# Sampling stage: columns and coordinates of two fields in one DMA, edges stored a pair later, signs and shares stored from SyncE

**Trace summary.** How to read it: one execution, slowest core, us unless ns; L and a number is a source line. 1 busy time by engine, 2 the same in 40 slices (tenths; PEclk the granted TensorE clock), 3 DMA queues, 4 the chain that set the end, 5 groups by cost and what they waited for, 6 DMA issues and landing times. The chain is left out here.

```text
span 4076.9 us, 40828 instructions; the slowest of 8 cores (4007.0 to 4076.9 us)
## 1 busy us (share of the span) xinstructions
PE 2708.2 (66%) x15312; PEld 1216.2 (30%) x15312; DVE 1494.8 (37%) x2472; ACT 953.0 (23%) x1864; POOL 815.8 (20%) x841
## 2 busy tenths in 40 slices
PE   3999998798994333442441877777775556655669
PEld 2788886683441111111110111111111111111112
DVE  7465655440001000000323544444443444434442
ACT  6212121222220000000011433333332333322320
POOL 3101111101000000000211433333332323333332
PEclk9999999898896667676766888888887778777889
DMA  3101011538686886776993222222222222222212
GB/s 89 37 29 47 29 37 47 175 114 244 234 271 146 146 123 108 110 124 84 141 146 121 89 97 99 97 98 99 97 98 95 93 96 95 92 91 93 98 65 66
DMA packets 299260, 434.12 MB, mean 106 GB/s; under 512 B 110148, under 2 KB 193624, under 8 KB 295992
## 3 DMA queue, kind: packets, MB, share of 16 engines
q1 hardware_dynamic: 229048, 319.90, 26.8%
q10 hardware_dynamic: 62848, 89.34, 12.2%
q0 software_dynamic: 7168, 22.26, 1.7%
HBM read 371.45 MB, written 55.79 MB: 105 GB/s over the span
## 5 line engine op out<-in xcount | busy, mean ns | idle before, releaser
L1924 DVE SCALAR_TENSOR_TENSOR smp_picked<-ready_picks,ready_column,smp_line 128x512 f32<-128x512 bf16 x1024 | 709.0, 744 | 866.5 <-PE smp_line L1822 795.9
L1822 PE MATMUL smp_line<-smp_near,smp_columns 64*64 64x512 f32 x4096 | 618.3, 677 | 515.4 <-POOL smp_near L1992 495.3
L1883 ACT ACTIVATE smp_away<-smp_t 128x512 int32<-128x512 f32 x1024 | 556.1, 595 | 1063.7 <-PE smp_t L1783 696.6
L1992 POOL TENSOR_SCALAR smp_near<-smp_away 128x1024 f32<-128x1024 int32 (+1 forms) x544 | 547.4, 1010 | 521.9 <-ACT smp_away L1883 450.7
L294 PE MATMUL att_proj<-feats_coarse,att_w_coarse 128*128 128x512 f32 x768 | 306.3, 399 | 19.0 <-POOL att_w_fine L480 19.0
L1063 PE MATMUL exp_acc<-window_w,window_mix 128*128 128x512 f32 x256 | 146.8, 739 | 251.6 <-DVE exp_mixed L1078 222.3
L1822 PEld LDWEIGHTS smp_line<-smp_near,smp_columns 64*64 64x64 f32 x4096 | 116.6, 141 | 630.9 <-issue 591.3
L1832 PE MATMUL smp_value_ps<-smp_picked,ready_fold 128*32 128x512 f32 x2048 | 304.1, 669 | 1.0 <-DVE smp_picked L1924 1.0
L296 PE MATMUL att_proj<-feats_fine,att_w_coarse 128*128 128x512 f32 x768 | 300.4, 391 | 0.0
L295 PE MATMUL att_proj<-feats_coarse,att_w_fine 128*128 128x512 f32 x768 | 300.1, 391 | 0.0
L1783 PE MATMUL smp_t<-ready_coords,ready_spread 64*128 64x512 bf16 x1024 | 208.7, 404 | 116.3 <-PEq L37 63.3
(11 more groups left out here) (218 smaller groups left out, 2720.0 us busy)
## 6 DMA issues: line engine op xcount, KB each, us to landing
ready_picks<-picks SPq DMA_DIRECT2D x256, 512.0 KB
win_slots<-in_Wv_w_dram SPq DMA_DIRECT2D x64, 1024.0 KB
exp_w<-in_Wout_w_dram ACTq DMA_DIRECT2D x16, 2048.0 KB
window_w<-in_Wout_w_dram ACTq DMA_DIRECT2D x14, 2048.0 KB
attended<-exp_y SPq DMA_DIRECT2D x128, 66.0 KB, 15.8
off_x_in<-attended SPq DMA_DIRECT2D x8, 1056.0 KB
ln_x<-in_tokens_dram SPq DMA_DIRECT2D x16, 512.0 KB
w_ring<-in_Wqk_p_dram SPq DMA_DIRECT2D x16, 512.0 KB
```

Source lines behind the costliest of these rows:

```text
L1822: last = pe.matmul(lines[i][half * SIDE:(half + 1) * SIDE, :], columns[slot][d, :], by[d, half, :], start=True, stop=True)
L1883: act.activation(to[:, half, :], t[:], ACT.Abs, scale=ONE).then_inc(away_done, 1)
L1924: dve.scalar_tensor_tensor(picked[(PAIR * tile + i) % (2 * GROUP)][:].rearrange("p (r x) -> p r x", r=PHASES), picks[m][:, i, :].rearrange ...
L1992: pool.tensor_scalar(to, by, -1.0 / ONE, 1.0, ALU.mult, ALU.add).then_inc(near_done, 1)
```

**Old kernel.**

| what | us |
|---|---|
| time, median of 3 runs | 4072.2 (4054.47 to 4093.07) |
| profiled execution, its own time | 4078.66 |
| its span on the slowest core (all cores 4007.0 to 4076.9) | 4076.9 |
| PE busy | 2708.2 (66%) |
| DVE busy | 1494.8 (37%) |
| ACT busy | 953.0 (23%) |
| POOL busy | 815.8 (20%) |

**Computes.**

```python
def _L1_conv_ref(x, W_ref, b_ref, W_ws, b_ws):
    BS, C, H, W, K = (4, 16, 96, 96, 3)
    KE = K * K; M = (KE - 1) // 2; P = K // 2
    def _grid_sample_zeros(feat, xn, yn):
        B, Cc, Hh, Ww = feat.shape
        ix = ((xn + 1.0) * Ww - 1.0) * 0.5
        iy = ((yn + 1.0) * Hh - 1.0) * 0.5
        ...
        return g(y0i, x0i) * (1 - wy) * (1 - wx) + g(y0i, x1i) * (1 - wy) * wx + g(y1i, x0i) * wy * (1 - wx) + g(y1i, x1i) * wy * wx
    B, Cc, Hh, Ww = x.shape
    off = jax.lax.conv_general_dilated(x, W_ref, (1, 1), ((P, P), (P, P)), dimension_numbers=('NCHW', 'OIHW', 'NCHW')) + b_ref[None, :, None, None]
    off = off.transpose(0, 2, 3, 1).reshape(B, Hh, Ww, Cc, M, 2)
    sym = 2.0 * (K // 2) - off
    zeros = jnp.zeros((B, Hh, Ww, Cc, 1, 2), x.dtype)
    offs = jnp.concatenate([off, zeros, sym], axis=-2)
    base = jnp.stack(jnp.broadcast_arrays(gh[:, None], gw[None, :]), axis=-1)   # gh, gw: linspace(0, 1)
    coords = offs + base[None, :, :, None, None, :]
    samp = _grid_sample_zeros(x, coords[..., 0], coords[..., 1])
    scr = samp.transpose(3, 4, 0, 1, 2).reshape(B, Hh, Ww, Cc, KE)
    out = jnp.einsum('bhwck,ck->bhwc', scr, W_ws) + b_ws
    return out.transpose(0, 3, 1, 2) + x
```

**Change tried.** The column numbers move into `planes`, beside the coordinates, so one store carries five planes. A column load now has 32 lanes as its outermost dimension, and both images and two fields in one transfer; coordinates too are loaded for two fields at once, so the tiles hold two fields and are released two at a time. `store_edges` runs one body later, and the terms' load waits for the samples of one whole channel rather than for all pairs before. In `offset_planes`, signs and shares are stored by SyncE with a semaphore of their own.

```diff
 # offset_planes
-        STORES = 16 * (SPANS * (1 + PARITIES) + 2 * PHASES + 2)
+        STORES, SHARED = 16 * (SPANS + 2), 16 * 2 * PHASES
+            def store_shares(g):
+                s, images = g % SLOTS, slice(g * IMAGES, (g + 1) * IMAGES)
+                sp.wait_ge(share_done, (g + 1) * UNITS)
+                for r in range(PHASES):
+                    for to, src in ((coords.signs, out[s][r:FULL:PHASES, SIGN_AT, :]), (coords.shares, share_out[s][r:FULL:PHASES, :])):
+                        sp.dma_start(to[images].rearrange("b f (n r x) -> (b f) n r x", n=CHUNKS, r=PHASES)[:, :, r],
+                                     src.rearrange("p (n x) -> p n x", n=CHUNKS)).then_inc(shared[s], 16)
             for g in range(GROUPS):
                 load(g)
+                if g >= IN_SLOTS:
+                    store_shares(g - IN_SLOTS)
...
                 for h in range(SPANS):
                     act.dma_start(coords.planes[:, h, images].rearrange("v b f (r x) -> (b f r) v x", r=PHASES),
-                                  out[s][:, 0:PARTS, h * COLS:(h + 1) * COLS]).then_inc(stored[s], 16)
-                    for t in range(PARITIES):
-                        act.dma_start(coords.picks[images, :, h, t].rearrange("b f (r x) -> (b f) r x", r=PHASES),
-                                      out[s][:, PICKS_AT + t, h * COLS:(h + 1) * COLS]).then_inc(stored[s], 16)
-                for r in range(PHASES):
-                    for to, src in ((coords.signs, out[s][r:FULL:PHASES, SIGN_AT, :]), (coords.shares, share_out[s][r:FULL:PHASES, :])):
-                        act.dma_start(to[images].rearrange("b f (n r x) -> (b f) n r x", n=CHUNKS, r=PHASES)[:, :, r],
-                                      src.rearrange("p (n x) -> p n x", n=CHUNKS)).then_inc(stored[s], 16)
+                                  out[s][:, 0:SIGN_AT, h * COLS:(h + 1) * COLS]).then_inc(stored[s], 16)
 # Coordinates, Ready
-        self.planes = dram("planes", (PARTS, SPANS, BATCH, FIELDS, SPAN_PIX), BF16)
-        self.picks = dram("picks", (BATCH, FIELDS, SPANS, PARITIES, SPAN_PIX), BF16)
+        self.planes = dram("planes", (SIGN_AT, SPANS, BATCH, FIELDS, SPAN_PIX), BF16)
...
-        self.coords = [sb(f"coords{m}", [FULL, SPAN_PIX], BF16) for m in range(FIELD)]
-        self.picks = [sb(f"picks{m}", [FULL, PAIR, SPAN_PIX], BF16) for m in range(FIELD)]
+        self.coords = [sb(f"coords{t}", [FULL, LOADED, SPAN_PIX], BF16) for t in range(FIELD // LOADED)]
+        self.picks = [sb(f"picks{t}", [FULL, PAIR, LOADED, SPAN_PIX], BF16) for t in range(FIELD // LOADED)]
...
-    def picks_of(self, q, m, at):
+    def picks_of(self, q, t, at):
         b, c = images(q)
-        return [(self.picks[m][:, i, :], at.picks[b.start + i, c * FIELD + m].rearrange("h t x -> (h t) x").unsqueeze(1)
-                 .broadcast_to([SPANS * PARITIES, SIDE // PARITIES, SPAN_PIX])) for i in range(PAIR)]
+        fields = slice(c * FIELD + t * LOADED, c * FIELD + (t + 1) * LOADED)
+        columns = SIDE // PARITIES
+        return [(self.picks[t][h * SIDE + v * columns:h * SIDE + (v + 1) * columns],
+                 at.planes[PICKS_AT + v, h, b, fields].unsqueeze(0).broadcast_to([columns, PAIR, LOADED, SPAN_PIX]))
+                for h in range(SPANS) for v in range(PARITIES)]
 # sample_and_weigh, SyncE
+            def reload(q, t):
+                last = q * STEPS + SEQ.index((t + 1) * LOADED * SPAN_TILES - 1)
+                sp.wait_ge(spread_done, last + 1)
+                load(ready.coords_of(q + 1, t, at), coords_loaded[t])
+                sp.wait_ge(picked_done, (last + 1) * PAIR)
+                load(ready.picks_of(q + 1, t, at), picks_loaded[t])
+
             def body(q, slot, before, after, unit):
+                if q > 1:
+                    store_edges(q - 2)
                 if unit is not None:
 
                     since(sp, y_done, unit - 1)
-                    samples_written(q - 1)
+                    samples_written(IN_C)
                     load_unit(unit, 1 - slot)
...
-                for m in range(FIELD):
-                    if m == FIELD - 1:
-                        if before:
-                            store_values(q - 1)
-                        store_centre(q)
-                    if after:
-
-                        last = q * STEPS + SEQ.index((m + 1) * SPAN_TILES - 1)
-                        sp.wait_ge(spread_done, last + 1)
-                        load(ready.coords_of(q + 1, m, at), coords_loaded[m])
-                        sp.wait_ge(picked_done, (last + 1) * PAIR)
-                        load(ready.picks_of(q + 1, m, at), picks_loaded[m])
+                if after:
+                    reload(q, 0)
                 if before:
-                    store_edges(q - 1)
+                    store_values(q - 1)
+                store_centre(q)
+                if after:
+                    reload(q, 1)
```

More of the change, by code:

```diff
@@ L1182, in offset_planes @@
         edge_link, edge_done = sem("edge_link"), sem("edge_done")
-        stored = [sem(f"stored{s}") for s in range(SLOTS)]
+        stored, shared = ([sem(f"{n}{s}") for s in range(SLOTS)] for n in ("stored", "shared"))
         block = ctx.enter_context(nc.Block())
@@ L1228, in _ @@
                     sp.wait_ge(stored[0], STORES)
+                    sp.wait_ge(shared[0], SHARED)
                     for to, src in ready.of_pair(0, own, coords):
@@ L1231, in _ @@
                         loads += 1
+            for g in range(GROUPS - IN_SLOTS, GROUPS):
+                store_shares(g)
+            for s in range(SLOTS):
+                sp.wait_ge(shared[s], len(range(s, GROUPS, SLOTS)) * SHARED)
             sp.wait_ge(ready_loaded, loads * 16)
@@ L1266, in distance @@
                     since(act, stored[slot(n)], g // SLOTS * STORES)
+                    since(act, shared[slot(n)], g // SLOTS * SHARED)
                     c = SIDE
@@ L1290, in store @@
                 act.wait_ge(odd_done, (g + 1) * UNITS)
-                act.wait_ge(share_done, (g + 1) * UNITS)
                 act.wait_ge(edge_done, g + 1)
@@ L1450 @@
 PER_SPAN = SPAN_TILES // 2
+LOADED = 2
 USED = FOLD_GROUPS * SPANS
@@ L1509, in __init__ @@
         self.mixed_image = sb("mixed_image", [FULL, OWN, SIDE // 8 + 2, PAD])
-        halves = [t[:].bitcast(F32) for t in (*self.coords, *self.edge_coords)]
+        halves = [*(t[:].rearrange("p m x -> p (m x)").bitcast(F32) for t in self.coords), *(t[:].bitcast(F32) for t in self.edge_coords)]
         zeros = [*halves, self.spread[:].rearrange("p e n -> p (e n)").bitcast(F32), self.sums[:], self.mixed_image[:]]
@@ L1516, in image_of, with coords_of @@
         return [(self.image[q % 2][:], own[q * PAIR:(q + 1) * PAIR, 1:1 + SIDE, 1:1 + SIDE])]
-    def coords_of(self, q, m, at):
+    def coords_of(self, q, t, at):
         b, c = images(q)
-        return [(self.coords[m][h * XROW:h * XROW + DATA, :], at.planes[:, h, b, c * FIELD + m]) for h in range(SPANS)]
-    def picks_of(self, q, m, at):
+        fields = slice(c * FIELD + t * LOADED, c * FIELD + (t + 1) * LOADED)
+        return [(self.coords[t][h * XROW:h * XROW + DATA], at.planes[0:PARTS, h, b, fields]) for h in range(SPANS)]
+    def picks_of(self, q, t, at):
         b, c = images(q)
-        return [(self.picks[m][:, i, :], at.picks[b.start + i, c * FIELD + m].rearrange("h t x -> (h t) x").unsqueeze(1)
-                 .broadcast_to([SPANS * PARITIES, SIDE // PARITIES, SPAN_PIX])) for i in range(PAIR)]
+        fields = slice(c * FIELD + t * LOADED, c * FIELD + (t + 1) * LOADED)
+        columns = SIDE // PARITIES
+        return [(self.picks[t][h * SIDE + v * columns:h * SIDE + (v + 1) * columns],
+                 at.planes[PICKS_AT + v, h, b, fields].unsqueeze(0).broadcast_to([columns, PAIR, LOADED, SPAN_PIX]))
+                for h in range(SPANS) for v in range(PARITIES)]
     def edges_of(self, q, at):
@@ L1548, in of_pair @@
     def of_pair(self, q, own, at):
-        return [load for m in range(FIELD) for load in (*self.coords_of(q, m, at), *self.picks_of(q, m, at))] + [
+        return [load for t in range(FIELD // LOADED) for load in (*self.coords_of(q, t, at), *self.picks_of(q, t, at))] + [
             *self.edges_of(q, at), *self.image_of(q, own)]
     def loads(self, ins):
-        for_rows = [(t[row + DATA:row + ROWS_, :], ins["base_rows"][0, :, 0:SPAN_PIX])
-                    for t in self.coords for row in (0, XROW)]
+        for_rows = [(t[row + DATA:row + ROWS_, m, :], ins["base_rows"][0, :, 0:SPAN_PIX])
+                    for t in self.coords for m in range(LOADED) for row in (0, XROW)]
         for_edges = [(t[row + DATA:row + ROWS_, m * SIDE:(m + 1) * SIDE], ins["base_rows"][axis, :, 0:SIDE])
@@ L1628, in sample_and_weigh @@
         value_ps = ps("value_ps", [FULL, COLS])
-        coords_loaded = [sem(f"coords_loaded{m}") for m in range(FIELD)]
-        picks_loaded = [sem(f"picks_loaded{m}") for m in range(FIELD)]
```

(31 more changed lines are left out.)

**Estimate beforehand.** Sampling was taken as bound by column loads on about four of sixteen DMA engines. Savings of 552 us in 31 pairs and perhaps 30 us in offsets and first load gave 4072 - 582 = 3490 us, range 3380 to 3610.

**Effect.** The edit saved 13.3% of the run time.

| what | before | after |
|---|---|---|
| median of the runs made together, us | 4067.8 | 3546.9 |
| ratio (95% interval) | | 0.8667 (0.8633 to 0.8700) |
| span of the profiled execution, slowest core | 4076.9 | 3513.6 |
| from the first to the last centre copy, 31 pairs | 1682.1 | 1182.5 |
| one pair | 54.3 | 38.1 |

521 us went by the medians, 542 by the ratio; 3490 had been forecast, with a range of 3380 to 3610.

What follows compares the result with a forecast made beforehand.

Steps and rivals of the forecast that it cites:

- The cause: Sampling stage: the old column load keeps about four of sixteen DMA engines busy; 32 lanes outermost spread it over all sixteen.
- The path: Sampling stage: slow column loads delay the image load, GpSimd idles 14.05 us, TensorE waits; afterwards TensorE is what is left.
- The size of a pair: Sampling stage: a pair falls from 54.3 to 36.5 us, which over 31 pairs saves 552 us.
- few us for waits: Sampling pair: the remainder of 36.5 us beside about 31 us of large matmuls and 2 us for edge, centre and join.
- The rate: Column loads: 4 MB a pair take about 11 us on sixteen engines, about 44 us on four at some 23 GB/s each.
- The offsets and the first load: Offsets stage and the first pair's 4 MB load: perhaps 30 us more gain, with fewer stores for ScalarE to issue.
- The strongest way to end slower: Column loads: no spread, two fields land in 22 us, pairs wait 2 to 3 us longer, about 4150 us; slower: 0.03.

**Why the prediction was right, and by how much its parts missed.**

The forecast was 3490 us (3380 to 3610), 582 us less than before; the changed kernel took 3546.9 us, and by the ratio of 0.8667 it gained 542 us. Two kinds of pairs are told apart below: in the last 15 of the 32 pairs of the sampling stage GpSimd also multiplies stored samples by their weights, the terms, for which SyncE issues one more load of 288 KB.

**The cause.** The forecast said that the columns' loads bound the sampling stage, since their four outermost rows kept four of sixteen DMA engines busy, and that 32 lanes outermost would spread them over all. That is what happened, and it is the main cause of the gain. With only the column load of the old kernel changed, from two DMAs a field with four rows outermost to four with 32 lanes outermost, the time fell from 4049 to 3472 and 3481 us, the mean DMA share in sampling rose from 0.26 to 0.64 and a pair went from 54.3 to 36.6 us. With everything changed but the column load and the place where its numbers are stored, the share stayed at 0.26, a pair took 56.3 us and the kernel 4091 us. With the changed kernel's column loads cut into loads of eight lanes the share stayed at 0.45, under a half, and the kernel took 4053 us. The Trainium skill states this rule in "DMA: Bandwidth & Descriptors", section "Why a DMA increments its semaphore by 16 and not by 1": the number of engines is the largest one up to 16 that divides the slowest dimension on both sides. By that rule the old load (4 rows against 128 partitions) has 4 engines, the eight lanes 8 and the new load 16; the shares of 0.26, 0.45 and 0.68 in the traces are in line with it, with the other transfers on top and pauses within. The traces give the mean over sixteen engines, not each engine's own share.

**The path.** The forecast followed the wait from the columns through the image load behind them (14 us of GpSimd a pair) to TensorE, and said that TensorE would be left as the bound, with a higher granted clock. In pairs without terms this holds: TensorE is busy 379 of 400 us at a granted clock of 0.98 (286 us at 0.83 before), and the wait for the image is gone. In pairs with terms it does not: in a stretch of them TensorE is busy 313 of 400 us, and GpSimd's wait for the terms' load holds the pair.

**The size of a pair.** It had been put at 36.5 us and is 38.1 us; this is the term that was mis-sized, 31 x 1.65 = 51 us less gain in sampling than forecast, where the whole kernel by the ratio is 40 us short. The mean hides two errors that partly cancel. A pair without terms takes 32.6 us, less than forecast: TensorE is busy for 0.95 x 32.6 = 31 us of it, where 33 us had been put down, and under 2 us of waits are left instead of 3.5. A pair with terms takes 44.0 us: the "few us for waits" had no room for GpSimd's 11.3 us of waiting for the terms' load. The forecast had said that storing the edges a pair later frees the terms; it took away SyncE's wait for the samples, but the load came to stand behind 2 MB of columns of two fields, and from issue to landing it went from 3.0 to 10.0 us. With this load issued ahead of these columns instead, a pair with terms took 33.4 us and the kernel 3354.7 us, a ratio to the old kernel of 0.8305 against 0.8667.

**The rate.** The columns of a pair were to take 11 us, at 23 GB/s an engine as before. This step was wrong, though the sum did not rest on it: in the changed kernel 151 GB/s at a share of 0.68 are 151 / (0.68 x 16) = 13.9 GB/s an engine, so all transfers of a 32.6 us pair keep the engines busy for 0.68 x 32.6 = 22 us. Without terms that costs nothing, as 22 is less than 32.6; with terms it is what the small load stands behind. The Trainium skill has a bound near this, in "SBUF — State Buffer", section "Door 1: The DMA port swizzle": 32 neighbouring partitions reach only 8 of the 16 ports. An estimate from that page, 8 of 16 ports at a total of 435 GB/s, is 218 GB/s or 13.6 for each of sixteen engines; the measured 13.9 is near it, but with the old kernel's program order and the new load it was 14.9, above it. By the same page eight neighbouring partitions reach two ports, an estimate of 54 GB/s for one load at a time. With loads of eight lanes 126 GB/s were moved, so the bound does not carry over simply to loads queued behind each other. No run here varied the ports alone: this cause is not shown.

**The offsets and the first load.** 30 us had been forecast for them together; it was 34 us on the slowest cores, 36 by the median of all cores (292 to 256 us). By the median the order of the load alone gave 12 us (280 us) and the other edits without it 16 (276.5 us), so neither alone accounts for it.

**The other side.** The strongest way to end slower had been priced at 2 to 3 us more a pair if the load did not spread: two fields released together come too late. With the old load put into the changed kernel a pair was 2.0 us longer (56.3 against 54.3) and the kernel took 4091 us, but the agreement is luck: pairs without terms took 51.2 us against 51.3 before, although VectorE waited more for its columns (356.6 against 70.5 us in all), and the whole loss lies in the pairs with terms, 61.8 against 57.4 us, where the terms' load took 13.7 us to land instead of 3.0. So the other edits are no gain in sampling; beside the spread load they cost 1.5 us a pair (38.1 against 36.6), again in the pairs with terms, and give some 24 us back in the offsets (280 to 256 us).

**What to carry to other kernels.**

A DMA share that stood flat at 0.26 while one engine after another waited on small loads was here a queue working on four of sixteen engines, not a light load: look at the outermost dimension of the large transfers before anything in the program order. Where a load repeats a row on many partitions, try the repeated lanes outermost, and many of them: 32 lanes a load gave the gain, eight took nearly all of it back. When a bulk load gets faster, look for the small load that now stands behind it and is needed first, and issue that one ahead.

**What the runs showed of the hardware.**

Column loads with 4, 8 or 32 entries in their outermost dimension gave a mean DMA share of 0.26, 0.45 or 0.68 of the sixteen engines in the pairs without terms. The rate of one engine, bytes over its busy time, fell as more worked on the same columns: 98 / (0.26 x 16) = 23.6 GB/s with rows of four outermost, 17.5 with eight lanes, 13.9 with 32 lanes (14.9 with 32 lanes and one field a load, 153 GB/s at 0.64). A share of 0.68 is thus not 2.6 times the bytes of 0.26: the rate of the core rose by a factor of 1.54, from 98 to 151 GB/s, and was no longer the bound.

The number of engines does not set this rate alone. With loads of eight lanes the same engines moved 126 GB/s in the pairs without terms, 83% of the rate of sixteen, but 89 and then 73 GB/s in the pairs with terms, at a share of 0.44 and 0.42: 12.6 and 10.9 GB/s an engine, and 71.1 us a pair against 44.0. What slowed the engines there is open.
